# One attention and mixture-of-experts layer on one core: the last two batches leave the software pipeline's loop and get PSUM banks of their own

### What does this kernel compute?

```python
w = weight[itok_B_3_7];  c = einsum('bsi,boi->bso', x, w)
q, k, v = rope(c @ Wq), rope(c @ Wk), c @ Wv
scores = where(causal, -inf, einsum('bgptd,bgsd->bgpts', q, k))
x = x + reshape(softmax(scores / sqrt(16)) @ v) @ Wo
y = x @ W.T + 0.5 * (x @ lora_A[itok_B_0_2]) @ lora_B_w.T
logits = y @ W_router.T
rw, sel = top_k(logits, 2);  g = softmax(rw) spread over the 8 experts
x = x + y @ W_base.T + b_base + 2 * sum_e g_e * (y @ A_e.T) @ B_e.T
```

### Which lines change?

The loop ends with round 6. What rounds 7, 8 and 9 held is written out behind it on every engine, in another order, and the backs of batches 6 and 7 use other PSUM banks: batch 6 has its context in `y_ps` and `c_ps` and its output projection in `y_ps`; batch 7 has its context in `c_ps` and score bank 0, its output projection in score bank 1 and its FFN in score banks 2 and 3. The transposed maxima of batch 7 are in `d_ps`. The waits that guard the banks change with them. The second half of batch 5's FFN moves from the end of round 6 to behind the scores of batch 7. On VectorE the gating of batch 5's experts moves from between the first two quarters of batch 7's maxima to behind batch 6's context; on ScalarE the split of batch 6's x1 moves from between batch 7's two sets of exponentials to behind them. The parts left out at "..." put the bank chosen by `attn_ps`, `ctx_ps`, `max_ps`, `left_ps` or `right_ps` in the place of the fixed one.

```diff
--- before.py
+++ after.py
@@ -209,13 +209,21 @@
 
 
         FUSED = 2 * (KT + 1)
+
+
+        ctx_ps = lambda r, e: ((c_ps, s_ps[0]) if r == LAST else (y_ps, c_ps) if r == LAST - 1 else (c_ps, d_ps))[e]
+        attn_ps = lambda r: s_ps[1] if r == LAST else y_ps if r == LAST - 1 else x_ps
+        max_ps = lambda t: d_ps if t == LAST else c_ps
+        left_ps = lambda r: s_ps[2] if r == LAST else c_ps
+        right_ps = lambda r: s_ps[3] if r == LAST else x_ps
         fused_cols = (slice(0, HALF), slice(HALF, FFN))
         fused_ps = lambda n: (x_ps, c_ps)[n % 2][:, 0:HALF]
         four_times = lambda t: t[:, :, :].unsqueeze(2).broadcast_to([P, KT, P // LR, LR])
 
         f32 = lambda ap: ap.bitcast(F32)
         flat = lambda t: t[:, :, :].rearrange("p a b -> p (a b)")
-        ROUNDS = range(-1, BATCH + 2)
+        ROUNDS = range(-1, BATCH - 1)
+        LAST = BATCH - 1
         batch = lambda b: 0 <= b < BATCH
         tile_rows = lambda j: slice(j * TILE, (j + 1) * TILE)
 
@@ -294,6 +302,10 @@
                     store(q)
                 if batch(t):
                     load_batch(t)
+            store(LAST - 2)
+            load_batch(LAST)
+            store(LAST - 1)
+            store(LAST)
             sp.wait_ge(out_free, 16 * (BATCH + 1))
 
         @block.gpsimd
@@ -378,6 +390,9 @@
                     split_xt(g)
                 if batch(r):
                     add_bias(r)
+            for r in (LAST - 1, LAST):
+                split_a(r)
+                add_bias(r)
 
         @block.scalar
         def _(act):
...
@@ -548,6 +563,22 @@
                     split_low(r)
                 if batch(t):
                     split_a(t)
+            exp_top(LAST - 2)
+            spread_maxima(LAST)
+            split_context(LAST - 1)
+            exp_scores(LAST, 0)
+            split_hidden(LAST - 2)
+            exp_scores(LAST, 1)
+            split_x1(LAST - 1)
+            split_low(LAST - 1)
+            split_context(LAST)
+            split_a(LAST)
+            exp_top(LAST - 1)
+            split_hidden(LAST - 1)
+            split_x1(LAST)
+            split_low(LAST)
+            exp_top(LAST)
+            split_hidden(LAST)
 
         @block.vector
         def _(dve):
...
@@ -709,11 +740,11 @@
                 dve.wait_ge(x_in, 16 * (r + 1))
                 if r > 0:
                     dve.wait_ge(x1b_ready, r)
-                nc.vector.tensor_tensor(x1[:, :], x_ps[:, :], x_nat[:, :], ALU.add).then_inc(x1_ready, 1)
+                nc.vector.tensor_tensor(x1[:, :], attn_ps(r)[:, :], x_nat[:, :], ALU.add).then_inc(x1_ready, 1)
 
             def split_x1(r):
                 dve.wait_ge(x1t_hi, r + 1)
-                low_of(flat(x1_t.lo), x_ps[:, :], flat(x1_t.hi)).then_inc(x1t_lo, 1)
+                low_of(flat(x1_t.lo), attn_ps(r)[:, :], flat(x1_t.hi)).then_inc(x1t_lo, 1)
 
             def split_low(r):
                 dve.wait_ge(low_hi, r + 1)
...
@@ -847,6 +878,44 @@
                     split_experts()
                 if batch(r):
                     split_low(r)
+            choose_experts(LAST - 2)
+            add_x_base(LAST - 2)
+            maxima(LAST, 0)
+            maxima(LAST, 1)
+            turn_context(LAST - 1, 0)
+            scale_context(LAST - 1, 0)
+            maxima(LAST, 2)
+            maxima(LAST, 3)
+            split_maxima(LAST)
+            turn_context(LAST - 1, 1)
+            scale_context(LAST - 1, 1)
+            turn_back(LAST - 1)
+            gate_hidden(LAST - 2)
+            split_context(LAST - 1)
+            add_x(LAST - 1)
+            split_hidden(LAST - 2)
+            turn_context(LAST, 0)
+            scale_context(LAST, 0)
+            add_out(LAST - 2)
+            split_x1(LAST - 1)
+            turn_context(LAST, 1)
+            scale_context(LAST, 1)
+            turn_back(LAST)
+            split_low(LAST - 1)
+            split_context(LAST)
+            choose_experts(LAST - 1)
+            add_x_base(LAST - 1)
+            gate_hidden(LAST - 1)
+            add_x(LAST)
+            split_hidden(LAST - 1)
+            split_x1(LAST)
+            add_out(LAST - 1)
+            split_low(LAST)
+            choose_experts(LAST)
+            add_x_base(LAST)
+            gate_hidden(LAST)
+            split_hidden(LAST)
+            add_out(LAST)
 
         @block.tensor
         def _(pe):
@@ -887,9 +956,9 @@
                 pe.wait_ge(max_split, 2 * (t + 1))
                 if t == 0:
                     pe.wait_ge(fused_lo, 4)
-                if t > 0:
+                if 0 < t < LAST:
                     pe.wait_ge(ctx_turned, 2 * t - 1)
-                nc.tensor.transpose(c_ps[:, SIDE], max_cols[:, :, :, :].rearrange("t j i h -> t (j i h)"), ident[:, :]
+                nc.tensor.transpose(max_ps(t)[:, SIDE], max_cols[:, :, :, :].rearrange("t j i h -> t (j i h)"), ident[:, :]
                                     ).then_inc(max_t, 1)
 
             def score_t(t, e):
@@ -918,14 +987,20 @@
 
                 if e == 0:
                     pe.wait_ge(v_ready, 2 * (r + 1))
-                    if r > 0:
+                    if r == LAST:
+                        pe.wait_ge(ctx_turned, 2 * r)
+                    elif r == LAST - 1:
+                        pe.wait_ge(q_lo, BATCH)
+                    elif r > 0:
                         pe.wait_ge(x_base_added, r)
-                elif r > 0:
+                elif r == LAST - 1:
+                    pe.wait_ge(x_base_added, r)
+                elif 0 < r < LAST:
                     pe.wait_ge(ht_lo, r)
                     pe.wait_ge(low_lo, r)
                 for j in range(PAIRS):
                     pe.wait_ge(exped, 8 * r + PAIRS * e + j + 1)
-                    mm = nc.tensor.matmul((c_ps, d_ps)[e][tile_rows(j), :], v_ones[r % 2][e][:, j, :, :], probs_t[e][j],
+                    mm = nc.tensor.matmul(ctx_ps(r, e)[tile_rows(j), :], v_ones[r % 2][e][:, j, :, :], probs_t[e][j],
                                           start=True, stop=True)
                 mm.then_inc(ctx_done, 1)
 
@@ -972,20 +1047,26 @@
             def project_out(r):
                 pe.wait_ge(o_lo, KT)
                 pe.wait_ge(ctx_hi, r + 1)
-                if r > 0:
+                if r == LAST:
+                    pe.wait_ge(exped, 8 * BATCH)
+                elif r == LAST - 1:
+                    pe.wait_ge(ctx_turned, 2 * r + 1)
+                elif r > 0:
                     pe.wait_ge(out_ready, r)
-                with_high(x_ps[:, :], ctx_t, o_w, slice(0, D))
+                with_high(attn_ps(r)[:, :], ctx_t, o_w, slice(0, D))
                 pe.wait_ge(ctx_lo, r + 1)
-                with_low(x_ps[:, :], ctx_t, o_w, slice(0, D)).then_inc(attn_done, 1)
+                with_low(attn_ps(r)[:, :], ctx_t, o_w, slice(0, D)).then_inc(attn_done, 1)
 
             def transpose_x1(r):
                 pe.wait_ge(x1_ready, r + 1)
-                transposes(x_ps, x1).then_inc(x1t_done, 1)
+                transposes(attn_ps(r), x1).then_inc(x1t_done, 1)
 
             def project_low(r):
                 f = r + 2
                 if batch(f):
                     pe.wait_ge(k_lo, 2 * (f + 1))
+                if r >= LAST - 1:
+                    pe.wait_ge(ht_lo, r)
                 pe.wait_ge(x1t_hi, r + 1)
                 pe.wait_ge(x1t_lo, r + 1)
                 pe.wait_ge(a_lo, r + 1)
@@ -999,6 +1080,10 @@
             def project_ffn(r, n, to):
                 if r == 0:
                     pe.wait_ge(fused_lo, FUSED)
+                if n == 1 and r == LAST - 1:
+                    pe.wait_ge(out_ready, r)
+                if n == 0 and r == LAST - 1:
+                    pe.wait_ge(ctx_turned, 2 * r + 3)
                 with_high(to[:, 0:HALF], x1_t, fused_w, fused_cols[n])
                 with_low(to[:, 0:HALF], x1_t, fused_w, fused_cols[n], last=False)
                 pe.wait_ge(low_lo, r + 1)
@@ -1006,13 +1091,15 @@
 
             def transpose_hidden(q):
                 pe.wait_ge(hidden_ready, 6 * (q + 1))
+                if q == LAST - 2:
+                    pe.wait_ge(max_spread, BATCH)
                 nc.tensor.transpose(d_ps[:, SIDE], hidden[:, :], ident[:, :]).then_inc(ht_done, 1)
 
             def finish_ffn(q):
                 pe.wait_ge(b_lo, 1)
                 pe.wait_ge(ht_hi, q + 1)
-                for to, cols, first in ((x_ps[:, 0:HALF], slice(LEFT, D), False),
-                                        (x_ps[:, HALF:D], slice(0, LEFT), True)):
+                for to, cols, first in ((right_ps(q)[:, 0:HALF], slice(LEFT, D), False),
+                                        (right_ps(q)[:, HALF:D], slice(0, LEFT), True)):
                     nc.tensor.matmul(to, hidden_t.hi, moe_b.hi[:, cols], start=first, stop=False)
                     nc.tensor.matmul(to, hidden_t.hi, moe_b.lo[:, cols], start=False, stop=False)
                     if not first:
@@ -1101,12 +1188,38 @@
                     fuse(9)
                 if batch(r):
```

(46 more changed lines are left out.)

### What does the profiler show before the change?

One profiled execution on the slowest core, in us unless ns is written; L12 is line 12 of the kernel. 1 busy time (PEld: TensorE's weight loads), 2 busy tenths in 40 slices (PEclk: granted clock), 3 DMA queues, 4 the chain that ended last, 5 costly groups with the idle time before them and its releaser, 6 DMA issues.

```text
span 281.7 us, 5626 instructions
## 1 busy us (share of the span) xinstructions
PE 240.7 (85%) x1968; PEld 179.1 (64%) x1968; DVE 182.8 (65%) x908; ACT 117.7 (42%) x269; POOL 86.6 (31%) x92
## 2 busy tenths in 40 slices
PE   0664799999699999999999999999999975985783
PEld 0444589887377866677577658665967753672582
DVE  2682756333983888489748976896689489237324
ACT  2776142557446155614562364436324610540110
POOL 7107314505816052506430662148001300020100
PEclk9967589999899999999999999999999999599778
DMA  5999430050004301520160026002001100110000
GB/s 149 339 330 343 146 97 0 3 186 2 5 9 93 134 1 47 154 72 3 47 219 6 3 64 209 0 3 84 2 0 41 47 2 0 48 40 0 37 0 37
DMA packets 20000, 21.16 MB, mean 75 GB/s; under 512 B 6405, under 2 KB 11525, under 8 KB 19973
## 3 DMA queue, kind: packets, MB, share of 16 engines
q1 hardware_dynamic: 19972, 20.81, 23.4%
HBM read 18.71 MB, written 2.10 MB: 74 GB/s over the span
## 4 chain that ended last, share of the span: by engine, by line
PE 56%; DVE 24%; ACT 8%; issue 8%; SPq 2%; DMA 2%; POOL 0%; DVEq 0%
PE bank L855 8%; PE bank L860 8%; PE bank L856 7%; DVE thrown L622 7%; PE bank L994 3%; PE bank L882 3%; PE bank L928 3%; DVE turned L640 3%; PE bank L866 3%; PE bank L1042 2%; PE bank L942 2%; DVE late L555 2%; PE bank L943 2%; PE bank L944 2%; PE bank L1043 2%
## 5 line engine op out<-in xcount | busy, mean ns | idle before, releaser
L332 POOL TENSOR_TENSOR cond_w_lo<-cond_raw,cond_w_hi 128x512 fp32r<-128x512 f32 x28 | 36.4, 1312 | 71.1 <-ACT cond_w_hi L385 71.1
L622 DVE CUSTOM_DVE_ANT_0 thrown<-bank,causal 128x128 f32<-128x128 f32 x256 | 56.2, 284 | 0.0
L348 POOL TENSOR_TENSOR rope_b<-rope_a,rope_b 128x128 f32<-128x128 f32 (+1 forms) x16 | 16.3, 1016 | 53.2 <-DVE rope_b L674 53.2
L855 PE MATMUL bank<-qkv_w_hi,c_t_hi 128*128 128x512 f32 (+1 forms) x64 | 23.4, 381 | 1.4 <-DVE c_t_lo L555 1.4
L942 PE MATMUL bank<-cond_w_hi,xt_hi 128*128 128x512 f32 x32 | 14.4, 451 | 9.5 <-DVE cond_w_lo L555 9.5
L856 PE MATMUL bank<-qkv_w_lo,c_t_hi 128*128 128x512 f32 (+1 forms) x64 | 22.3, 364 | 0.0
L357 POOL TENSOR_TENSOR x_bias<-x,bias_row 128x512 f32<-128x512 f32 x8 | 10.2, 1278 | 36.4 <-DVE x L712 36.4
L855 PE MATMUL bank<-fused_w_hi,late 128*128 128x324 f32 x64 | 21.1, 339 | 0.0
L622 DVE DVE_READ_ACCUMULATOR2_ANT neg_max<- 128x1 f32 x256 | 20.8, 81 | 0.0
L856 PE MATMUL bank<-fused_w_lo,late 128*128 128x324 f32 x64 | 19.9, 321 | 0.0
L385 ACT ACTIVATE cond_w_hi<-cond_raw 128x512 fp32r<-128x512 f32 x32 | 17.8, 622 | 5.0 <-DMA cond_raw<-cond_w_t 4.9
(11 more groups left out here) (148 smaller groups left out, 632.7 us busy)
## 6 DMA issues: line engine op xcount, KB each, us to landing
cond_raw<-cond_w_t SPq DMA_DIRECT2D x7, 1024.0 KB, 5.6
xt_raw<-x_t SPq DMA_DIRECT2D x8, 256.0 KB, 6.0
x_nat<-x SPq DMA_DIRECT2D x8, 256.0 KB, 2.6
out<-out_sb SPq DMA_DIRECT2D x8, 256.0 KB, 2.0
cond_raw<-cond_w_t SPq DMA_DIRECT2D x4, 256.0 KB, 3.9
stage_a<-w_q SPq DMA_DIRECT2D x4, 256.0 KB, 5.2
stage_b<-w SPq DMA_DIRECT2D x4, 256.0 KB, 4.7
stage_a<-base_t SPq DMA_DIRECT2D x1, 1024.0 KB, 7.4
```

Source lines behind the costliest of these rows:

```text
L332: pool.tensor_tensor(cond_w.lo[:, k, :], cond_raw[:, k, :], f32(cond_w.hi[:, k, :]), ALU.subtract).then_inc(cond_lo, 1)
L348: pool.tensor_tensor(qk[:, at:at + w], rope_a[:, at:at + w], rope_b[:, at:at + w], ALU.add).then_inc(qk_ready, 1)
L622: nc.vector.tensor_tensor_reduce(thrown[:, p % 2, j, e, :], s_ps[j][:, at:at + P], causal[:, :], -1.0, -MASKED, ALU.add, ALU.min, neg_max[ ...
L855: nc.tensor.matmul(out, lhs.hi[:, k, :], rhs.hi[:, k, cols], start=(k == 0), stop=False)
```

### How fast was the old version?

| | |
|---|---|
| median of 3 runs | 281.39 us (278.2, 281.39, 283.87) |
| profiled execution: its time, its span | 283.47 us, 281.7 us |
| PE, PEld busy | 240.7 us (85%), 179.1 us (64%) |
| DVE, ACT, POOL busy | 182.8 us (65%), 117.7 us (42%), 86.6 us (31%) |
| mean granted TensorE clock | 0.936 |
| chain that ended last | PE 56%, DVE 24%, ACT 8%, issue 8% |

### What did the forecast say?

No engine was taken as full: the chain is VectorE's up to batch 7's maxima, then TensorE's, with pauses and low clock. Gains 6.4 + 3 = 9.4 us from 281.4 give 272 us, range 267.5 to 276.5.

### Did it help?

Change in run time: -3.8%.

The changed kernel takes 270.13 us (median of 4 runs, 269.66 to 270.62) against 281.61 us (4 runs, 278.2 to 283.87) for the kernel before: ratio 0.962, 95% interval 0.957 to 0.967, so it is faster by 3.8%; the medians lie 11.5 us apart. Ratios leave out the slow runs of a kernel, those over 1.5% above its fastest, while medians are of all runs, so the two can differ a little.

A forecast was written before the change was run, and what follows sets the result against it.

The forecast's parts named there:

- The gating of batch 5 leaves the maxima and the second context turn goes behind them: VectorE, batch 7's maxima: with both moved and half of FFN 5 in the wait, the maxima's transpose comes 2.3 us earlier.
- batch 7's projection starts about 6.4 us earlier: TensorE, last batch: output projection starts about 5.5 to 6.5 us before 261.45 us; 6.4 us enters the sum.
- 3.06 for the wait for batch 7's context: TensorE before batch 7's output projection: the 3.06 us wait goes, as that context is turned and split during batch 6's FFN.
- 1.2 for waits for batch 6's hidden: TensorE, batch 6's FFN: about 1.2 us of waits for its hidden go as well.
- Some 3 us come from the clock between that projection and the end: Last 20.3 us: denser TensorE and batch 6's finish in the x1 pause give back some 3 us.
- Some 1 us was to be lost because batch 6's x1 waits behind both sets of exponentials: ScalarE: split_x1 of batch 6 stands behind both exponentials of batch 7, taken as a 1 us loss.
- The strongest way to no gain: New pauses ahead of the maxima, x1 behind exponentials: only some 4 us back, 277 us; within 2% 0.18, slower 0.04.

### Why was the prediction right?

The forecast was 272 us, between 267.5 and 276.5, and the kernel took 270.13 us. The main cause of the measured gain is that batch 7's maxima and context are no longer held behind batch 6's and batch 5's work, so that TensorE's pauses close, and about half of what that is worth comes as clock. In the pair of traces 11.6 us are gained from batch 5's low-rank step on, which both kernels reach in the same order. With 30 products that nobody reads put into the pauses of the kernel before, and nothing else changed, the stretch from the maxima's transpose to the end fell by 5.7 us (2.5 us up to batch 7's output projection, 3.2 us behind it) and the kernel from 281.9 to 276.3 us in the medians, 5.6 of the 11.5 us. The rest, 11.6 - 5.7 = 5.9 us, is put down to the order: 2.2 us up to the maxima, 3.7 us behind them.

- The gating of batch 5 leaves the maxima and the second context turn goes behind them, forecast as 2.3 us. Measured 2.2 us. With only the gating put back between the maxima, their transpose and the end came 1.8 us later, and the kernel took 273.2 us. The other 0.4 us were not tested alone.
- Batch 7's context is done inside batch 6's FFN, so that batch 7's projection starts about 6.4 us earlier, the 2.3 us at the maxima included. The mechanism was right, and this is the term that was too small: it starts 8.5 us earlier (29.8 against 38.3 us behind batch 5's low-rank step). The forecast's own terms (2.3 at the maxima, 3.06 for the wait for batch 7's context, 1.2 for waits for batch 6's hidden, less 1 for batch 6's x1) add up to 5.6, not to 6.4 us, and the waits for batch 6's hidden are 0.65 us (0.19 and 0.46) in the trace of before. That the forecast came so near the time owes something to the 0.8 us that no term gives. What was left out is the clock ahead of the projection, the 2.5 us that the fillers win there. Batch 7's transposed scores and batch 6's projection ran at the low level before, 7.7 us together from the maxima's transpose on; in the changed kernel they take 5.2 us, and a pause of 0.7 us lies between them. The low stretch did not vanish. It lies 8 to 12 us behind the low-rank step now, under the maxima, on products that nobody waits for, in place of 16 to 22 us.
- Some 3 us come from the clock between that projection and the end. Measured 3.1 us: that stretch went from 20.25 to 17.15 us, and the fillers alone, in the order of before, bring it to 17.09 us. The projection takes 2.9 in place of 4.6 us, the low-rank step 1.1 for 1.6, the first FFN half 2.0 for 3.0.
- Some 1 us was to be lost because batch 6's x1 waits behind both sets of exponentials. About that size (0.4 and 0.5 us), but only half of it is ScalarE's: in the changed kernel the transposes end at 243.66 us, ScalarE takes them up at 244.08 us and is done at 244.71 us, and VectorE, which first scales batch 7's context and adds batch 5's output, starts the low half at 245.19 us.
- The strongest way to no gain was that new pauses keep the clock low for both output projections, at 277 us. New pauses did come (2.15 us ahead of the scores), and the clock did fall behind them to 0.84 of full in that window, but the products were at the full rate again when the maxima's transpose brought the chain over to TensorE.

The change is named for its banks. The banks alone, with each engine's order as before, took 282.1 us against 281.9 us for the kernel before. But the order needs them: with only batch 7's projection put back into the bank that holds batch 6's FFN, and so behind that batch's finish and output, the kernel took 279.4 us in the median (275.1 us at the least), and the projection started 4.9 us later. And with only batch 7's context put back behind batch 6's FFN it took 279.5 us, and ended 7.9 us later by the trace. These undoings cost more than the 3.7 us that the order is worth behind the maxima, and each opens pauses again and so brings back a part of the low clock as well: in the second, 3.1 of the 7.9 us are slower products, 1.6 us in batch 6's low-rank step and FFN and 1.5 us in batch 7's projection. So in this change order and clock are not two gains that simply add up: the pauses that the order closes are what the clock falls behind. How the 5.7 us and the 3.7 us would divide in another execution stays open, as the stretch in which the clock is low moves from run to run.

### What carries over to other kernels?

In the drain of a software pipeline, look at what each engine waits for when the next batch's front is no longer there to fill the pauses, and write those rounds out: the next piece of independent work belongs into the pause, and buffers that the drain leaves idle can break the reuse that forbids it. A new buffer gives nothing until the order uses it. Price a pause on TensorE with the slow products behind it, on the chain only; a cheap way to learn that price is to fill the pause with products that nobody reads.

### What did the runs show of the hardware?

From one start to the next, a product of 128x512 took 0.23 us at full clock and 0.43 us at the lower level of the two (1.2 and 2.4 GHz). The lower level did not always come at once: in the kernel before, behind the 3.06 us pause, the first four products of the projection took 0.23 to 0.30 us each, and 0.41 to 0.43 us only from the fifth on:

```profile
262.21 0.42 PE L856 MATMUL bank<-shared,late 128*128 128x512 f32 x1
262.45 0.61 PE L855 MATMUL bank<-shared,late 128*128 128x512 f32 x1
262.86 0.63 PE L856 MATMUL bank<-shared,late 128*128 128x512 f32 x1
```

The Trainium skill, "TensorE: Matmul & The Clock Gate", Part 1 on the HAM clock gate, says that the throttled state is the default, that activity releases it, and that the number of slow products changes from run to run of one kernel. Which state is the default no run here shows, and slow products were not counted from run to run. The times fit the last point: the kernel before took from 278.73 us, at a mean granted clock of 0.960, to 283.89 us, at 0.936, on one chip.

Not expected was how close the changed kernel's four runs lie: within 1 us (269.66 to 270.62 us, clock 0.965 and 0.966). The kernel with the projection back in its old bank, with pauses on the chain, spreads as the one before does: 275.07 to 280.83 us in ten runs. That closing the pauses narrows the spread is not shown by this: four runs are few, and four runs with the pauses filled spread over 2.6 us (274.86 to 277.42), four with batch 7's context behind batch 6's FFN over 2.0 us. Nor was it expected that work can be added for a gain: 30 more products made the kernel before 5.6 us shorter.
